# Recurrence inputs of a decoder megakernel: all exponentials of the softplus ahead of all its logarithms

**Profile.** The page is one execution under the profiler, slowest core; times in us unless marked ns, Lnnn a source line. Parts: engine busy times, 40 slices in busy tenths (PEclk is TensorE's granted clock), DMA queues, the critical chain, the costliest instruction groups (busy, mean ns, idle before and its releaser), DMA issues. The chain is left out here.

```text
span 830.4 us, 14688 instructions
## 1 busy us (share of the span) xinstructions
PE 733.4 (88%) x5232; PEld 589.2 (71%) x5232; DVE 532.7 (64%) x1061; ACT 418.2 (50%) x866; POOL 339.3 (41%) x238
## 2 busy tenths in 40 slices
PE   5989999564699859859999999987899999999997
PEld 4777776354588747346677777666788888888886
DVE  5645555566687779579999999866544444444443
ACT  3534445486335235897877777352433333333331
POOL 2520011301134522129999999811233333333332
PEclk9959999786799979959999999998899999999999
DMA  9950000000000000385452620001234343433311
GB/s 338 343 169 2 1 2 2 0 1 1 1 1 1 1 1 1 55 212 98 81 124 61 145 44 10 2 0 58 70 90 125 96 119 102 117 104 115 106 44 52
DMA packets 32132, 60.09 MB, mean 72 GB/s; under 512 B 11147, under 2 KB 20619, under 8 KB 30924
## 3 DMA queue, kind: packets, MB, share of 16 engines
q1 hardware_dynamic: 32076, 59.35, 25.6%
HBM read 57.96 MB, written 9.78 MB: 82 GB/s over the span
## 5 line engine op out<-in xcount | busy, mean ns | idle before, releaser
L1874 DVE TENSOR_TENSOR_SCAN m_h<-m_decay,m_u 128x256 f32<-128x256 f32 x256 | 152.2, 664 | 8.1 <-PE m_u L1911 4.0
L1806 ACT ACTIVATE m_decay<-m_deltaT,m_A 128x256 f32<-128x256 f32 x256 | 109.1, 497 | 39.3 <-DVE m_h L1874 38.8
L2196 POOL TENSOR_TENSOR e_act<-e_gated,e_share_rows 128x512 f32<-128x512 f32 x48 | 78.8, 1642 | 121.8 <-DVE e_gated L2365 121.8
L1842 POOL TENSOR_TENSOR m_h<-m_h,m_C 128x1024 f32<-128x1024 f32 x48 | 113.3, 2381 | 23.8 <-DVE m_h L1874 23.7
L2365 DVE TENSOR_TENSOR e_gated<-e_silu,e_up 128x512 f32<-128x512 f32 x56 | 38.6, 689 | 108.3 <-ACT e_silu L2330 81.3
L1911 PE MATMUL m_u<-m_b_diag,m_dxT 128*128 128x256 f32 x512 | 82.2, 306 | 5.4 <-PEq L1264 3.9
L2330 ACT ACTIVATE e_silu<-e_gate 128x512 f32<-128x512 f32 x56 | 33.5, 598 | 101.8 <-PE e_gate L280 101.8
L1911 PEld LDWEIGHTS m_u<-m_b_diag,m_dxT 128*128 128x128 f32 x512 | 69.5, 198 | 17.9 <-issue 12.0
L1936 PE MATMUL m_y<-m_h,identity 64*64 64x256 f32 x512 | 69.0, 389 | 0.7 <-ACT m_y_crossed_sb L1814 0.7
L1936 PE MATMUL m_y_crossed<-m_h,identity 64*64 64x256 f32 x512 | 69.0, 389 | 0.0
L280 PE MATMUL e_out<-e_weights_high,e_act_high 128*128 128x256 f32 x224 | 63.4, 283 | 0.8 <-DVE e_act_low L2401 0.8
(11 more groups left out here) (370 smaller groups left out, 1927.9 us busy)
## 6 DMA issues: line engine op xcount, KB each, us to landing
e_weights<-in_experts SPq DMA_DIRECT2D x28, 384.0 KB, 4.1
diag_scratch<-in_zeros SPq DMA_DIRECT2D x8, 1025.0 KB, 24.2
m_b_diag<-diag_scratch SPq DMA_DIRECT2D x32, 256.0 KB, 10.3
m_C<-c_scratch SPq DMA_DIRECT2D x6, 1024.0 KB, 9.8
e_share_rows<-share_scratch SPq DMA_DIRECT2D x16, 384.0 KB, 3.8
e_share_rows<-share_scratch SPq DMA_DIRECT2D x16, 256.0 KB, 3.8
m_wide<-c_scratch SPq DMA_DIRECT2D x2, 1024.0 KB, 10.2
e_share_rows<-share_scratch SPq DMA_DIRECT2D x16, 128.0 KB, 3.2
```

Of the source, the lines that this page charges most:

```text
L1806: a = eng.activation(dec[:, k % ND, n, :], keep.delta[:, e, b * S:(b + 1) * S], ACT.Exp, scale=keep.A[:, s:s + 1])
L1842: eng.tensor_tensor(hb[:, k % NB, :, :], hb[:, k % NB, :, :], keep.C[m % 3][:, q % 2, :, :], ALU.mult).then_inc(p_r, 1)
L1874: h = eng.tensor_tensor_scan(hb[:, k % NB, n, :], dec[:, k % ND, n, :], inputs[:, n, :], 0.0, ALU.mult, ALU.add)
L2196: eng.tensor_tensor(AC[:, h, :], GU[:, h, :], rows, ALU.mult).then_inc(ac_r.sem, 1)
```

**Starting point.**

| what | value |
|---|---|
| time, median of 3 runs | 827.54 us (826.33 to 829.52) |
| the profiled execution's own time | 832.18 us |
| its span | 830.4 us |
| PE (TensorE matmul) busy | 733.4 us, 88% |
| DVE (VectorE) busy | 532.7 us, 64% |
| ACT (ScalarE) busy | 418.2 us, 50% |
| POOL (GpSimd) busy | 339.3 us, 41% |

**Task.**

```python
x = silu(conv(x @ W_in.T) + conv_b)              # 4 x 256 x 512
A = -exp(A_log)
delta = softplus(x @ W_d1.T @ W_d2.T + b_d2)     # log(1 + exp(z))
Bt, Ct = x @ W_Bm.T, x @ W_Cm.T                  # 16 states
h = exp(d_t * A) * h + (d_t * x_t) * b_t         # for every time step
y = sum over states of h * c_t
```

**Change tried.** The exponentials of both halves get a place each in `m_exp_z` (8 tiles of 128 x 512 instead of 4). On ScalarE the second half's exponentials come directly after its `keep_d1`, then the first half's logarithms, then `keep_bc(1)`, then the repeats and high copies of the slots with the second half's logarithms between them. VectorE makes all four parts of z of the second half ahead of the first half's adds, and splits B ahead of the slots' low parts. TensorE finishes the second half's states and turns B ahead of the first slot's turn. Table loads in this block go from five (Exp, Ln, Exp, Ln, Exp) to three (Exp, Ln, Exp).

```diff
--- before.py
+++ after.py
@@ -1271,7 +1271,7 @@
         cin = sb("m_conv_in", [P, 2, 2, S + KC - 1])
         cv = sb("m_conv", [P, 2, 2, S])
         d1 = sb("m_d1T", [P, 2, HALF])
-        az, ez, lz = sb("m_abs_z", [P, 2, HALF]), sb("m_exp_z", [P, KE, HALF]), sb("m_ln_z", [P, 2, HALF])
+        az, ez, lz = sb("m_abs_z", [P, 2, HALF]), sb("m_exp_z", [P, 2 * KE, HALF]), sb("m_ln_z", [P, 2, HALF])
         bc = keep.bc
         b_parts = sb("m_b_parts", [NS, 2 * NBLK, 2, TB], F32R)
         small = w["m_small"][0]
@@ -1417,10 +1417,10 @@
             states(1, 0, 1)
             delta_out(1, 0, KE)
             eng.wait_ge(d1_r, 2)
+            states(1, 1, KE)
+            turn_b(1)
             keep.turn(eng, 0, D1)
-            states(1, 1, KE)
             keep.turn(eng, 1, D1)
-            turn_b(1)
             keep.turn(eng, 2, D1)
 
         @block.scalar
@@ -1481,10 +1481,9 @@
                         eng.activation(az[:, e % 2, :], Z[0][e][:, :], ACT.Abs, bias=b_d2[:, e:e + 1]).then_inc(az_r, 1)
                     eng.wait_ge(az_r, u + 1)
                     if i:
-                        eng.wait_ge(lz_r, e + 1)
-                        eng.activation(ez[:, e, :], az[:, e % 2, :], ACT.Exp, bias=b_d2[:, e:e + 1]).then_inc(ez_r, 1)
+                        eng.activation(ez[:, u, :], az[:, e % 2, :], ACT.Exp, bias=b_d2[:, e:e + 1]).then_inc(ez_r, 1)
                     else:
-                        eng.activation(ez[:, e, :], az[:, e % 2, :], ACT.Exp, scale=-1.0).then_inc(ez_r, 1)
+                        eng.activation(ez[:, u, :], az[:, e % 2, :], ACT.Exp, scale=-1.0).then_inc(ez_r, 1)
 
             def logs(i, lo, hi):
 
@@ -1493,7 +1492,7 @@
                     eng.wait_ge(ez_r, u + 1)
                     if u >= 2:
                         eng.wait_ge(dl_r, u - 1)
-                    eng.activation(lz[:, e % 2, :], ez[:, e, :], ACT.Ln, bias=1.0).then_inc(lz_r, 1)
+                    eng.activation(lz[:, e % 2, :], ez[:, u, :], ACT.Ln, bias=1.0).then_inc(lz_r, 1)
 
             eng.sem_inc(nm.xnT_ready, B)
             eng.wait_ge(w["m_wide"][1], 16)
@@ -1521,19 +1520,17 @@
             for e in range(KE):
                 eng.activation(keep.skip[:, e, :], nm.ident[:, :], ACT.Copy, scale=w_d[:, e:e + 1])
             keep_d1(1)
+            exps(1, 0, KE)
             logs(0, 0, KE)
+            keep_bc(1)
             keep.repeat(eng, 0)
             keep.repeat(eng, 1)
-            exps(1, 0, 2)
             keep.high(eng, 0, D1)
-            exps(1, 2, 3)
+            logs(1, 0, 2)
             keep.repeat(eng, 2)
-            exps(1, 3, KE)
-            keep_bc(1)
             keep.high(eng, 1, D1)
-            logs(1, 0, 2)
+            logs(1, 2, KE)
             keep.high(eng, 2, D1)
-            logs(1, 2, KE)
             keep_bt(1)
             nm.load_table(eng, ACT.Exp)
 
@@ -1620,16 +1617,14 @@
                 relu_z(e)
             eng.wait_ge(a_ready, 1)
             eng.tensor_scalar(keep.A[:, :], keep.A[:, :], -1.0, None, ALU.mult).then_inc(a_ready, 1)
-            delta(0, 0, 2)
-            parts_of_z(0, 1)
-            delta(0, 2, KE)
-            parts_of_z(1, KE)
+            parts_of_z(0, KE)
+            delta(0, 0, KE)
+            b_low(1)
             keep.low(eng, 0, D1)
-            b_low(1)
+            delta(1, 0, 2)
             keep.low(eng, 1, D1)
-            delta(1, 0, 2)
+            delta(1, 2, KE)
             keep.low(eng, 2, D1)
-            delta(1, 2, KE)
 
 
 class Diagonals:
```

**Estimate beforehand.** The prediction took ScalarE's serial preparation block to bound the recurrence's start: waits and slot rounds outweigh two saved loads, ending it near 369.6 instead of 364.4. That +5.2 us, passed on whole, gave 832.5 us, range 829.5 to 835.5.

**After the run.** The kernel now needs 0.91% more time.

The changed kernel took 837.18 us (median, 834.66 to 837.99), the kernel before 827.92 us beside it. The ratio, taken over runs made beside each other, is 1.0091, 95% interval 1.0064 to 1.0118: slower, by 5.3 to 9.8 us. The profiled execution of the changed kernel took 834.66 us (span 832.8 us); that of the kernel before had taken 832.18 us, above the four timings beside the changed kernel (826.33 to 829.52 us) and near the top of its 40 later ones (826.03 to 832.78 us). So the two spans differ by only 2.4 us, and they cannot be compared from their start: ScalarE's second copy of d1, up to which the two programs are the same, starts at 345.55 us in the trace of before and at 342.37 us in the trace of after. I therefore measure the changed stretch from that copy to the recurrence's first scan. It took 367.01 - 345.55 = 21.46 us before and 369.31 - 342.37 = 26.94 us after: **+5.48 us**.

What follows compares the result with a forecast made beforehand.

Steps and rivals of the forecast that it cites:

- The pace of the exponentials: Preparation block, ScalarE: second half's exponentials wait for z, paced by VectorE's pair of operations at 1.39 us each.
- B's turn ahead of the first slot, then three rounds in one PSUM bank: End of preparation: slot 0's high copy starts at 362.0 behind B's turn; two more slots follow at 2.6 us each.
- The two loads saved: ScalarE in the preparation block: two of five table loads go, 2 x 1.28 = 2.6 us of its time.
- the strongest way to the other side: Preparation block: VectorE waits and turns overlap better, ScalarE stays dense, the loads' 2.6 us come off: 825 us; no separate chance.
- The delay passed on whole: Recurrence: its scans run back to back on VectorE, so the preparation block's +5.2 us reaches the total whole.
- My sum: ScalarE's preparation block: third high copy at 367.2, then remaining work ends near 369.6 instead of 364.4, +5.2 us; 832.5 us in all.

**Why the prediction was right, and where its size is open.**

**The cause.** The changed kernel is slower because ScalarE, which leaves the preparation of the recurrence last, now waits where it used to work. From its second copy of d1 to the end of that block its busy time fell by 2.6 us (the two table loads) and its idle time rose from 0.84 to 8.92 us. Together that is +5.48 us until the recurrence's first scan, 26.94 instead of 21.46 us. With the first slots' repeats, turns and copies, which used to start ahead of them and run between them, standing behind all four exponentials of the second half, every wait of those exponentials is on the path, and nothing is left to fill the later waits for the turns.

**The pace of the exponentials: right.** My step was that the exponentials, with nothing ahead of them, wait for the second half's z, which VectorE's two operations per tile pace at 1.39 us. The exponentials started at 345.90, 347.29, 348.67 and 350.05, 1.38 us apart, and ScalarE waited 4.9 us for them. When the exponentials read data that was ready, and VectorE left out one of its two operations, the stretch fell from 26.94 to 20.98 us. 0.8 of these 6.0 us is not the wait itself: two turns on TensorE ran at a granted clock of 1.00 instead of 0.50 there, 1.22 instead of 2.04 us. Against the kernel before the lower clock is no cost, as B's turn and the slot's turn behind it took 2.05 us at 0.50 there too.

**B's turn ahead of the first slot, then three rounds in one PSUM bank: right.** My step was that the first slot's high copy stands behind B's split and turn, and that the others follow one by one. The rounds were forecast at 2.6 us; the three high copies started at 359.13, 361.73 and 364.32, 2.60 and 2.59 us apart. ScalarE waited 3.6 us for the turns in them. With B's part alone put back behind the first slots, the stretch took 25.30 us. So 1.6 of the 5.5 us is B's, and 3.8 us belongs to the exponentials ahead of both the logarithms and the slots.

**The two loads saved: right at 2.6 us of work, but they buy less than that.** I gave, as the strongest way to the other side, a time of 825 us if the waits overlapped well and the loads' 2.6 us came off. The runs show how far off that was. With the waits for VectorE gone the changed order reached 20.98 us, half a microsecond less than the old order (and not even that without the 0.8 us from the clock), and no gain in the time (ratio 1.0005, 0.9982 to 1.0028). In the old order, with all four later loads taken away, 5.1 us of them, the stretch became only 2.4 us shorter, 19.02 us, since VectorE's parts of z and the slots' turns lie close behind ScalarE.

**The swap of exponentials and logarithms is not the cost by itself.** With the first logarithms put back ahead of the exponentials, two loads more and B's part and the slots still behind, the stretch took 26.43 us and the kernel 836.00 us, nearly as the changed one. The swap is thus worth 0.5 us, B's part 1.6, and the remaining 3.4 us is, by subtraction, the slots' place behind the exponentials. That last share was not measured by itself: no run put the slots alone back.

**The delay passed on whole: right as far as the traces show, the size of the total open.** My sum was +5.2 us to the first scan (measured +5.48; the missing 0.3 us lies ahead of slot 0's high copy, where VectorE was still adding the first half's logarithms, so that the split of B began 0.96 us after the start of its copy, and not 0.66 as before) and 832.5 us in all. From the first scan to the end, before and after took 463.39 and 463.49 us. But the timed ratio is 1.0091, +7.5 us on 827.54, or 835.1 us, 0.4 us inside my range of 829.5 to 835.5, and the median of 837.18 us lies above it. The end of the range that it fell in is not one that my sum explains. The step that fell short is the last one, that the total moves by what this stretch moves. The old order with a plain delay of 5.95 us, and no reordering, came out at 1.0095, so whatever was added, if anything was, came with a delay alone as well. The intervals of both (5.3 to 9.8 us; 5.2 to 10.5 us) hold the delay itself. The code ahead of the stretch is the same in all these kernels, and still its end came between 342.36 and 345.55 us in eight traces, latest in that of the kernel before. That spread is as large as the 2 us in question, and whether those 2 us are chance or a part of the effect stays open.

TensorE's granted clock goes with these spreads. Up to the second d1 copy its mean was 0.90 or 0.91 in the four traces where the copy starts at 342.36 to 342.95 us, and 0.89 in the four with 344.18 to 345.55. Behind the first scan the end came after 463.4 to 463.7 us in six traces, and after 464.7 and 465.0 us in the two whose clock was lowest (0.87 and 0.85, against 0.89 to 0.91) in the 80 us that begin 160 us behind the first scan; one of the two is that of the plain delay. Over whole executions the mean clock was 0.940 in 40 of the kernel before and 0.934 in 11 of the changed one. Its longer stretch at a lower clock (0.72 against 0.77) makes up about half of that gap, by an estimate from these figures; what makes the rest is not shown.

**Grouping by table, and what a load costs.** In the Trainium skill, "ScalarE: Activation LUTs", the section "Rules for kernel authors" advises grouping transcendental functions by table set. Here the reordering that grouped them saved two loads and lengthened the stretch by 5.5 us net, because the work that had stood between the exponentials was what fed the other engines. By the same page of the Trainium skill, section "What ACT_TABLE_LOAD costs", a load takes about 1283 ns and a drain of about 1380 ns comes with it. The trace agrees with the first (1.28 us in every row) and not with the second: load and small activation together took 1.50 us, four of them added 5.95 us, and the measurement decides.

**What to carry to other kernels.**

Before grouping work to save a fixed cost, look at what the engine will wait for in the new order: a load of 1.28 us between two jobs is cheap if it lets each of them run while the other's inputs are being made. Count the idle time of the engine that leaves last, before and after, beside its busy time. When several short serial chains pass one engine and one PSUM bank, start the longest (here the slots' repeats, turns and copies) first and fill its gaps with the rest.

**What the runs showed of the hardware that was not expected.**

- A switch of ScalarE's tables cost its load and no more: five loads in a row, each with a 128 x 1 activation, followed each other every 1.50 us, 1.28 of it the load.
- The same program ahead of the changed stretch ended 3.2 us apart in eight traces (342.36 to 345.55 us), at a mean granted clock of 0.91 to 0.89. A difference of 2 us in this kernel is read from an anchor inside the trace, not from spans.
- TensorE's granted clock can change what an edit seems to be worth. After 7.42 us of idle TensorE made B's and the first slot's turn in 2.04 us at a granted clock of 0.50 (the 1.2 GHz level); where it had been idle for 2.33 us, the same two took 1.22 us at 1.00 (the 2.4 GHz level). In the kernel before, B's turn and the slot's turn behind it took 2.05 us at 0.50 with 0.97 us of idle just ahead, so the length of the last idle time alone does not tell the clock.
